# One core, two layers with attention and experts: the helpers of attention placed in other steps, so that the PSUM bank they share has gaps

## The chip, the core and the metric

One core of a Trainium2 chip. The time is that of one execution on the device, in microseconds (us). The engines are TensorE (PE, with its weight loads PEld), VectorE (DVE), ScalarE (ACT), GpSimd (POOL) and SyncE (SP), which issues nearly all DMAs here. Each engine works through its own instructions in order, and they wait for each other by semaphores alone.

## The reference

Activations are (4, 512, 128) in float32. Six sublayers follow each other, each with a layer norm in front:

```python
x = x + 0.5 * _L0_ffn_ref(_layernorm(x), ...)    # F0: 16 experts of 64, top 4 of 2 groups, plus a shared one
x = x + _L0_attn_ref(_layernorm(x), ...)         # AT: 16 heads of 8, causal
x = x + 0.5 * _L0_ffn_ref(_layernorm(x), ...)    # F1: the weights of F0
x = x + 0.5 * _L1_ffn_ref(_layernorm(x), ...)    # M0: 8 experts of 512, top 1, capacity 256
x = x + _L1_attn_ref(_layernorm(x), ...)         # RG: a gated linear recurrence
x = x + 0.5 * _L1_ffn_ref(_layernorm(x), ...)    # M1
```

In attention, `q`, `k`, `v` are projections of the normed x, `scores = q k^T / sqrt(8)` plus a causal mask, then softmax, the sum over `v`, and the output projection.

## The kernel before

All work is written out by hand: for each stage ("pre", "f0", "at", "f1", "m0", "rg", "m1") a loop over steps, and a table `side` that says which side operations stand in which step (`put` and `front`). Each engine's program walks the same steps (`besides`), so the table sets the order on every engine. PE's order is the list `plan_pe`.

**The stage "at"** has 160 units (`NU`): 4 batches by 4 groups of 4 heads (`g` = 0 to 15, four to a batch) by the 10 causal tile pairs of 128x128. Step i holds, on PE, P1 of unit i (scores of the four heads, 128x512, for the row maximum), then the side operations of the step, then P2 of unit i - 17 (`P_LAG`; scores again, transposed, with the maximum taken off), and in four steps of ten the product with v of 20 steps before (PV, `V_LAG`; steps that end in 3, 6, 8 and 9). DVE takes the tile maximum of P1 (L886), ACT the exp of P2 (L633), POOL zeroes the upper half of diagonal tiles (L532). P1 and P2 write the six banks `SL` in turn (`slot`): each waits until the unit six places before it is read. The stage has 180 steps. In the ffn stages "f0" and "f1", of 36 units and 38 steps, a step holds six 128x512 matmuls of `up` and eight 128x128 ones of `dn`.

**The side operations**, with the engines that they go through:
- S: statistics of the layer norm on DVE, then the power on POOL (`power`, L509). A: the normalisation on DVE (L784). T: four transposes on PE into bank `MB` (L1158), copied by ACT (`hi`, L607), the rest taken by DVE (`lo`, L797)
- Q, K: three matmuls each into `MB` (L1140 to L1142), ACT copy, DVE rest (L931); then SP writes six arrays of 256 KB to DRAM (`rows_out`, L404), from which the operands of the batch's four groups are loaded. V: twelve matmuls, ACT copy (L655), which from the third batch on waits until the `va` buffer has been used (PV of the batch two before)
- M: when a group's ten maxima are there, one transpose of them (L1236), ACT copy (L666); SP sends the row (`max_in`, L431) to the operand of P2
- OT: four transposes of a group's sums (L1294; the sums are copied by ACT, L697), DVE divides (L938, L940). FT: four transposes of a batch's heads (L1300), ACT copy, DVE rest (L945). PO: the output projection, added to x on DVE (L949)
- R, r0 to r4, W: the ffn's router. R goes through `MB` to a sigmoid on ACT, r0 to r4 are small DVE operations, W transposes the weights of the experts through `MB`

All of these that write PSUM write one bank, `MB`, which is bank 7 and lies outside the ring. `free_bank` lets the k-th user of `MB` in PE's order start only when the one before it has been read out (`misc_free`), which is ACT's copy for M and V, DVE's second read for T, Q, K and FT, DVE's division for OT.

**The table** is set in the loop below the heading "at". A shift says in which step the first of a name stands and `every` how far apart they are; negative steps fall into "f0" (three to a step), those from 180 on into "f1" (two to a step). Within a step the order is that of the tuple, and what `front` puts comes after.

**SP's order** in "at" is, per group: the operands of P1 of the next group (`first_scores_in`, waits for P1 of the group before it), `max_in` of the group before, `second_scores_in`, and after groups 1, 5 and 9 `rows_out` of the next batch.

Of the kernel before, what the change touches and what calls it, by code (L numbers as in the profile page):

```python
# [14 lines left out]
B, S = 4, 512  # L15
# [4 lines left out]
HG = NH // 4  # L20
# [23 lines left out]
ST_F0, ST_AT, ST_F1, ST_M0, ST_RG, ST_M1 = range(6)  # L44
# [5 lines left out]
UN = len(K_UNITS)  # L50
# [5 lines left out]
def build(nc, x_in, wup, wdn, proj, w1, w2, vecs, bias0, b2, consts, out):  # L56
    ctx = ExitStack()
    with ctx:
# [163 lines left out]
        NG, NU, NF = B * HG, UN * B * HG, NK * B  # L222

        P_LAG, V_LAG = 17, 20
# [3 lines left out]
        def put(key, i, *op):  # L228
            side.setdefault((key, i), []).append(op)

        def front(key, i, st, b, steps):
            for n, name in steps:
                put(key, i + n, name, st, b)


        L0_FRONT = [(-1, "S"), (0, "A"), (1, "T"), (2, "R"), (3, "r0"), (4, "r1"), (5, "r2"), (5, "r3"), (6, "r4"),
                    (7, "W")]
# [9 lines left out]


        for i in range(-40, NU + V_LAG + 20):
            for name, every, shift, count in (("S", UN * HG, -34, B), ("A", UN * HG, -30, B), ("T", UN * HG, -28, B),  # L250
                                              ("Q", UN * HG, -26, B), ("K", UN * HG, -25, B), ("V", UN * HG, -22, B),
                                              ("M", UN, UN + 2, NG), ("OT", UN, V_LAG + 12, NG),
                                              ("FT", UN * HG, V_LAG + 45, B), ("PO", UN * HG, V_LAG + 48, B)):
                n, rest = divmod(i - shift, every)
                if rest == 0 and 0 <= n < count:
                    if i < 0:
                        put("f0", NF + 2 + i // 3, name, ST_AT, n)
                    elif i < len(STEPS):
                        put("at", i, name, ST_AT, n)
                    else:  # L260
                        put("f1", (i - len(STEPS)) // 2, name, ST_AT, n)
        front("at", NU - 60, ST_F1, 0, [(3 * n, name) for n, (_, name) in enumerate(L0_FRONT)])

        def weighs_at(s, i):
            if s or i >= 14:
# [41 lines left out]
        for key, count in KEYS:  # L307
            for i in range(count):
# [17 lines left out]
                if key == "at":  # L326
# [3 lines left out]
                    g, n = divmod(i - V_LAG, UN)  # L330
# [11 lines left out]
        at = {op: i for i, op in enumerate(nmisc)}  # L342
# [1134 lines left out]
```

## Time and profile before

| | |
|---|---|
| median of 3 runs | 647.01 us (643.46 to 650.44) |
| the profiled execution | 644.97 us, its span 643.2 us |
| PE busy | 539.6 us, 84% of the span |
| DVE busy | 415.3 us, 65% |
| ACT busy | 249.9 us, 39% |
| POOL busy | 218.9 us, 34% |
| mean granted clock of TensorE | 0.932 |

Times of single instructions below come from the profiled execution, in us from the start of its span. "Busy" of PE is modelled: matmuls overlap, so where PE is full, the distance from start to start says more than the duration. The idle time in brackets in the timeline is that of the engine just before the instruction, and the arrow names what ended it.

### The profile page before, as it was taken

The page shows a single profiled execution, that of the slowest core. Times are in us where ns is not written, and L with a number is a line of the kernel's source. Part 1 is how long each engine was busy: PE and PEld are TensorE (multiplying, and loading weights), DVE is VectorE, ACT ScalarE, POOL GpSimd, SP SyncE. Part 2 cuts the span into 40 slices and gives each one's busy share as a digit, 9 for nine tenths or more (in the row PEclk, how much of TensorE's full clock was granted, in tenths as well). Part 3 has the DMA queues.
Part 4 walks back from the last instruction along what each step waited for, and adds up shares of the span by engine and source line. Part 5 has one row for each costly group of instructions (what it writes and reads, how often), then busy time and mean ns, then how long its engine had stood idle before and what let it go on. Part 6 is the DMA issues. An engine that isn't in the chain of part 4 may idle for free. (4 is left out here: it accounts for less than half of the span.)

```text
span 643.2 us, 9616 instructions
## 1 busy us (share of the span) xinstructions
PE 539.6 (84%) x3287; PEld 384.0 (60%) x3287; DVE 415.3 (65%) x1239; ACT 249.9 (39%) x439; POOL 218.9 (34%) x239
## 2 busy tenths in 40 slices
PE   5757998986997997899998989888988996676893
PEld 3636987764444443554544878777847954355593
DVE  5658776356775676778743786877555736585481
ACT  4233242221663554566566344442312305520130
POOL 2007444321221122212223443637450641227244
PEclk8888999986998999999999998889998999875998
DMA  8984133513331521522234240405012130111300
GB/s 288 379 209 132 37 132 101 177 30 121 101 98 40 153 61 48 167 64 68 77 123 176 120 150 3 140 26 155 12 43 71 39 91 1 33 34 47 79 27 30
DMA packets 45328, 62.46 MB, mean 97 GB/s; under 512 B 5890, under 2 KB 22816, under 8 KB 45024
## 3 DMA queue, kind: packets, MB, share of 16 engines
q1 hardware_dynamic: 43232, 58.02, 29.0%
q0 software_dynamic: 2048, 3.83, 1.8%
q8 instruction: 26, 0.43, 0.3%
q14 instruction: 22, 0.18, 0.1%
HBM read 40.77 MB, written 15.07 MB: 87 GB/s over the span
## 5 line engine op out<-in xcount | busy, mean ns | idle before, releaser
L886 DVE TENSOR_REDUCE tile_max<-ps 128x4 f32<-128x512 f32 x160 | 104.4, 685 | 34.2 <-PE ps L1258 18.2
L624 ACT ACTIVATE sil<-ps 128x512 f32<-128x512 f32 x72 | 43.0, 597 | 96.9 <-PE ps L1142 95.1
L633 ACT ACTIVATE arena_f<-ps 128x512 f32<-128x512 f32 x112 | 62.2, 598 | 40.2 <-PE ps L1271 39.7
L1271 PE MATMUL ps<-arena_r,krow 128*128 128x512 f32 x160 | 72.6, 463 | 0.5 <-ACT arena_f L633 0.4
L1255 PE MATMUL ps<-arena_r,qrow 128*128 128x512 f32 x160 | 71.2, 459 | 1.3 <-DVE xs L878 1.1
L1402 PE MATMUL ps<-maskb,identb 128*128 128x512 bf16 x247 | 61.4, 410 | 6.6 <-ACT mgb L599 5.2
L1140 PE MATMUL ps<-xh,wuh 128*128 128x512 f32 x144 | 65.4, 454 | 1.6 <-DVE act L873 1.5
L1215 PEld LDWEIGHTS ps<-wds,act 128*128 128x128 f32 x384 | 53.8, 206 | 12.1 <-POOL act L524 7.7
L1215 PE MATMUL ps<-wds,act 128*128 128x128 f32 x384 | 54.6, 291 | 7.1 <-POOL act L524 7.1
L1142 PE MATMUL ps<-xl,wuh 128*128 128x512 f32 x144 | 59.9, 416 | 0.0
L1141 PE MATMUL ps<-xh,wul 128*128 128x512 f32 x144 | 59.4, 412 | 0.0
L509 POOL TENSOR_TENSOR xs<-veps,mhalf 128x4 f32<-128x4 f32 x24 | 24.9, 1037 | 97.3 <-DVE veps L777 96.7
L524 POOL TENSOR_TENSOR act<-act,xf 128x512 f32<-128x512 f32 x28 | 36.6, 1307 | 57.1 <-DVE act L873 57.1
L873 DVE TENSOR_TENSOR act<-sil,ps 128x512 f32<-128x512 f32 x48 | 32.8, 684 | 34.9 <-ACT sil L624 34.4
L1255 PEld LDWEIGHTS ps<-arena_r,qrow 128*128 128x128 f32 x160 | 32.0, 201 | 34.2 <-DVE tile_max L886 18.6
L607 ACT CAST xh<-ps 128x512 fp32r<-128x512 f32 x24 | 14.1, 586 | 93.2 <-PE ps L1158 93.2
L1402 PEld LDWEIGHTS ps<-maskb,identb 128*128 128x128 bf16 x247 | 25.3, 104 | 38.0 <-issue 7.6
L1158 PE MATMUL ps<-cst,xn 128*128 128x128 f32 x96 | 16.8, 303 | 34.8 <-DVE xn L784 32.3
L532 POOL TENSOR_SCALAR_AFFINE_SELECT arena_f<-arena_f 128x512 f32<-128x512 f32 x32 | 20.3, 634 | 73.5 <-ACT arena_f L633 73.5
L532 POOL TENSOR_SCALAR_AFFINE_SELECT pt_b<-pt_b 128x512 f32<-128x512 f32 x32 | 20.3, 635 | 72.8 <-ACT pt_b L633 72.8
L784 DVE TENSOR_SCALAR xn<-xs 128x128 f32<-128x128 f32 x96 | 36.8, 464 | 4.4 <-POOL xs L509 4.4
L540 POOL DMA_INDIRECT disp<-xs,idx_s x32 | 31.9, 998 | 12.5 <-issue 7.3
(201 smaller groups left out, 1152.7 us busy)
## 6 DMA issues: line engine op xcount, KB each, us to landing
xf<-cw_rows SPq DMA_DIRECT2D x44, 256.0 KB, 3.6
cwb_own<-cw_rows SPq DMA_DIRECT2D x20, 256.0 KB, 3.7
arena_r<-qrow SPq DMA_DIRECT2D x2, 2048.0 KB, 17.7
arena_f<-in_w SPq DMA_DIRECT2D x2, 2048.0 KB, 10.0
qrow<-q_rows SPq DMA_DIRECT2D x16, 192.0 KB
arena_r<-k_rows SPq DMA_DIRECT2D x64, 48.0 KB
krow<-k_rows SPq DMA_DIRECT2D x16, 192.0 KB
arena_r<-q_rows SPq DMA_DIRECT2D x64, 48.0 KB
```

The lines of the kernel that those rows point to most:

```text
L532: pool.affine_select(out=d, in_=d, compare_op=ALU.is_ge, fill=0.0, base=0, pattern=[[0, 4], [1, P]], channel_multiplier=-1).then_inc(tri_d ...
L624: sc.activation(sil[:, n % 2, :], GU[n % 2][:, 0, :], ACT.Silu).then_inc(silu_done, 1)
L633: sc.activation(pt[k][:, :, P * (t - k):P * (t - k) + P], src, ACT.Exp, scale=DH ** -0.5).then_inc(exp_done, 1)
L784: ins = v.tensor_scalar(tile(st, b, j), x[:, 0:P], x[:, R_MEAN:R_RSTD], x[:, R_RSTD:ROW], ALU.subtract, ALU.mult)
L886: v.tensor_reduce(tile_max[g % 2][:, t, k, :], src, X, ALU.max).then_inc(max_done, 1)
L1140: pe.matmul(dst, ah, bh, start=start, stop=False)
L1141: pe.matmul(dst, al, bh, start=False, stop=False)
L1142: return pe.matmul(dst, ah, bl, start=False, stop=stop)
L1215: ins = pe.matmul(YF[b % 2][:, P * j:P * j + P], slot_of(s, i)[:, P * j:P * j + P], wds[:, (k - 1) % NK, :], start=(k == 0 and j == 0), st ...
L1255: ins = pe.matmul(dst, qrow[g % 2][:, P * q:P * q + P], kz[g % 2][:, :, P * k:P * k + P], start=True, stop=(k < q))
L1271: pe.matmul(dst, krow[g % 2][:, P * k:P * k + P], qz[g % 2][:, :, P * t:P * t + P], start=True, stop=True).then_inc(p2_done, 1)
L1402: pe.matmul(SL[0], identb[:, :], maskb[:, :].unsqueeze(1).broadcast_to([P, 4, P]), start=True, stop=True)
```

## The change

Only places in the table change. In the loop, the shifts of S, A, T, Q, K, V, OT, FT and PO; M stays. The router of the next ffn's first batch (T, R, r0 to r4, W and their S and A) had a place every three steps from step 100 on and gets a list of its own: S 94, A 97, T 98, R 108, r0 109, r1 110, r2 111, r3 113, r4 115, W 118 (before: S 100, A 103, T 106, R 109, r0 112, r1 115, r2 118, r3 121, r4 124, W 127).

```diff
@@ -247,10 +247,10 @@
         for i in range(-40, NU + V_LAG + 20):
-            for name, every, shift, count in (("S", UN * HG, -34, B), ("A", UN * HG, -30, B), ("T", UN * HG, -28, B),
-                                              ("Q", UN * HG, -26, B), ("K", UN * HG, -25, B), ("V", UN * HG, -22, B),
-                                              ("M", UN, UN + 2, NG), ("OT", UN, V_LAG + 12, NG),
-                                              ("FT", UN * HG, V_LAG + 45, B), ("PO", UN * HG, V_LAG + 48, B)):
+            for name, every, shift, count in (("S", UN * HG, -38, B), ("A", UN * HG, -35, B), ("T", UN * HG, -32, B),
+                                              ("Q", UN * HG, -30, B), ("K", UN * HG, -23, B), ("V", UN * HG, -21, B),
+                                              ("M", UN, UN + 2, NG), ("OT", UN, V_LAG + 15, NG),
+                                              ("FT", UN * HG, V_LAG + 48, B), ("PO", UN * HG, V_LAG + 50, B)):
@@ -259,7 +259,8 @@
-        front("at", NU - 60, ST_F1, 0, [(3 * n, name) for n, (_, name) in enumerate(L0_FRONT)])
+        front("at", NU - 60, ST_F1, 0, [(-6, "S"), (-3, "A"), (-2, "T"), (8, "R"), (9, "r0"), (10, "r1"), (11, "r2"), (13, "r3"),
+                                        (15, "r4"), (18, "W")])
```

For the first batch of attention, which falls into "f0", the steps are: before S 26, A and T 28, Q and K 29, V 30; after S 25, A 26, T 27, Q 28, K 30, V 31. For the last group and batch, in "f1": before OT 1, FT 2, PO 4; after OT 2, FT 4, PO 5.

## Rows read from the trace of the kernel before

**Rows 1.** Windows, two of the attention stage (start:end, length, busy per engine, clock, DMA)
```profile
200.00:250.00 50.00, 43.98 (x278) 23.07 (x271) 33.96 (x67) 26.38 (x51) 11.08 (x17) 1.00 0.32 96
250.00:300.00 50.00, 45.64 (x294) 24.88 (x293) 37.96 (x102) 29.05 (x54) 10.48 (x16) 1.00 0.31 90
```
**Rows 2.** Groups of instructions, 120 to 400 us: busy, mean ns, idle before and releaser
```profile
L886 DVE TENSOR_REDUCE tile_max<-ps 128x4 f32<-128x512 f32 x160 | 104.4, 685 | 34.2 <-PE ps L1258 18.2 <-PE ps L1255 15.9
```
**Rows 3.** PE's waits by releaser, 150 to 370 us (total, times, longest)
```profile
PE ps L1294 <- ACT mrow L666: 7.5, 14, 1.1
PE ps L1236 <- DVE xl L797: 4.2, 3, 1.4
PE ps L1158 <- DVE ol_ L945: 2.5, 2, 1.6
...
PE ps L1140 <- DVE q_lo L931: 1.9, 3, 0.7
...
PE ps L1286 <- POOL pt_b L532: 1.1, 3, 0.4
...
PE ps L1271 <- ACT arena_f L633: 0.4, 1, 0.4
```
**Rows 4.** Timeline of PE around two steps: start, duration, instruction, idle before it
```profile
235.06 0.27 PE L1236 MATMUL ps<-cst,mpad 128*128 128x128 f32 x1
235.68 0.66 PE L1294 MATMUL ps<-cst,pair 128*128 128x128 f32 x4 [0.35 <-ACT mrow L666]
236.09 0.48 PE L1271 MATMUL ps<-arena_r,krow 128*128 128x512 f32 x1
...
247.01 0.63 PE L1158 MATMUL ps<-cst,xn 128*128 128x128 f32 x4 [1.12 <-DVE xn L784]
249.04 0.33 PE L1236 MATMUL ps<-cst,mpad 128*128 128x128 f32 x1 [1.40 <-DVE xl L797]
...
252.34 0.39 PE L1140 MATMUL ps<-xh,pjh 128*128 128x512 f32 x1
...
253.03 0.40 PE L1271 MATMUL ps<-arena_r,krow 128*128 128x512 f32 x1
...
254.59 0.50 PE L1140 MATMUL ps<-xh,pjh 128*128 128x512 f32 x1 [0.70 <-DVE q_lo L931]
```
**Rows 5.** Timeline of PE, end of the first ffn stage: T0 and K0
```profile
110.92 0.63 PE L1158 MATMUL ps<-cst,xn 128*128 128x128 f32 x4 [1.63 <-DVE xn L784]
...
115.92 0.50 PE L1140 MATMUL ps<-xh,pjh 128*128 128x512 f32 x1 [1.40 <-DVE q_lo L931]
```
**Rows 6.** Timelines of PE and DVE, the first 18 attention steps
```profile
138.35 0.47 PE L1255 MATMUL ps<-arena_r,qrow 128*128 128x512 f32 x1 [1.15 <-DVE xs L878]
...
148.88 0.96 PE L1158 MATMUL ps<-cst,xn 128*128 128x128 f32 x4 [4.27 <-DVE xn L784]
...
157.55 0.63 PE L1271 MATMUL ps<-arena_r,krow 128*128 128x512 f32 x1
...
139.24 4.39 DVE L886 TENSOR_REDUCE tile_max<-ps 128x4 f32<-128x512 f32 x7 [1.24 <-PE ps L1258]
```
**Rows 7.** Windows of 4 us, the one behind batch 2's waits
```profile
196.00:200.00 4.00, 3.55 (x16) 1.91 (x16) 1.29 (x4) 1.45 (x3) 0.00 (x0) 0.60 0.01 2
```
**Rows 8.** Timeline of PE: FT1, and T of the next ffn
```profile
267.94 0.60 PE L1300 MATMUL ps<-cst,pair 128*128 128x128 f32 x4
...
269.94 0.66 PE L1158 MATMUL ps<-cst,xn 128*128 128x128 f32 x4 [0.94 <-DVE ol_ L945]
```
**Rows 9.** Timelines of SP and PE, and the landing times of the rows of `max_in`
```profile
123.93 1.61 SPq L409 DMA_DIRECT2D arena_r<-k_rows  x4
...
213.76 0.55 SPq L431 DMA_DIRECT2D arena_r<-mrow  x1
...
219.18 0.40 PE L1271 MATMUL ps<-arena_r,krow 128*128 128x512 f32 x1
...
DMA to landing us min/median/max: 1.8/1.8/4.6
```

## The prediction

> **What bounds the kernel now.** I first cut the span into windows [rows 1]. The change touches the attention stage (about 138 to 345 us), the last third of the feed-forward stage ahead of it and the first steps of the one behind. In 200 to 300 us TensorE (PE) is busy 44 and 46 us of each 50, VectorE (DVE) 34 and 38, ScalarE (ACT) 26 and 29. So PE sets the pace. The groups of instructions agree: 160 tile maxima on DVE take 104.4 us, and the PE work of the same 160 steps is two 128x512 matmuls, masks and the PV sums [rows 2]. Three such matmuls hold PE 0.69 us (252.34 to 253.03), 0.23 each [rows 4]. The ring of six score banks lets P1 run three steps ahead, so short DVE or ACT delays cost PE nothing, and what PE itself waits for costs its full length.
>
> Then I listed PE's waits from 150 to 370 us [rows 3]. Nearly all are of one kind: an operation that writes bank MB (bank 7) stands right behind another user of MB, and PE, which works in order, waits until ACT, or ACT and then DVE, has emptied it. The timeline shows the price of one [rows 4]. M starts at 235.06, OT behind it at 235.68, 0.62 later. OT's four transposes hold PE 0.41 (P2 starts at 236.09), about 0.10 each, so M, one product of that size, should hold it 0.13 at most; 0.49 us are lost where the row says 0.35 idle. The rule for the rest: lost = idle + 0.15 behind transposes, + 0.25 behind 512-column matmuls.
>
> **What the change does to the order.** I worked out both step tables. Before: M and OT share each step 10g+2, T joins them at steps 12, 52, 92; A is two steps ahead of T; Q and K are neighbours (14/15, 54/55, 94/95); in the ffn stage A0, T0 share step 28 and Q0, K0 share step 29. After, modulo 40: S and M 2, A and OT 5, T 8, Q 10, M 12, OT 15, K 17, V 19, M 22, OT 25, FT 28, PO 30, M 32, OT 35. No instruction is added or dropped, so PE's work stays the same and only waits can change. Terms (us, minus is gain):
>
> 1. *OT behind M.* 7.5 us in 14 waits [rows 3], + 14 x 0.14: **-9.5**. OT now comes three steps after M, which is over 3 us (207 us for 180 steps) against the 0.5 us that M's copy takes.
> 2. *T behind A, M behind T, K behind Q, batches 2 and 3* (b = 1 is in term 4). Two each of 1.12, 1.40 and 0.70 idle (batch 3's are [rows 4]; batch 2's differ by 0.01) = 6.4, + 6 x 0.2: **-7.6**. New in their place: M two steps after Q. Q to K start takes 2.25 us when waiting [rows 4]; between Q and M lie 0.71 of Q and five or six matmuls of 0.23, 1.9 together, so 0.35 remains, twice: **+0.7**.
> 3. *Ffn stage.* T0 waits 1.63 for A0's DVE work, K0 waits 1.40 for Q0 [rows 5]; + 0.2 each: **-3.4**. S0 moves to step 25 and A0 to 26; a step there is six matmuls of 0.23 and eight of 0.10 to 0.11, 2.3 us of PE against one product of 0.7 on DVE, so DVE has room. T0, Q0, K0, V0 are then one or two such steps apart, against the 1.6 us that a release takes. K0 goes one step later, so SP's rows_out(0), and behind it two weight loads and the first operand loads, move some 1.5 us later. The first key loads are issued at 123.93, and P1(0) at 138.35 waits for DVE's add (`xs`), not for them [rows 6, 9]: hidden by about 10 us.
> 4. *Steps 0 to 17.* Here PE has only P1 and DVE is the bound: tile maxima follow each other every 0.63 us (seven in 4.39). PE waits 4.27 for A1 because T1 at step 12 needs it, then 1.40, then 0.52, at a lowered clock, and P2(0) starts at 157.55 [rows 6] (the 0.52 and the two 0.70 of term 2 are the 1.9 in 3 of [rows 3]). New, run forward by the same durations: DVE units 0 to 2, S1 (1.4), units 3 to 5, A1 (1.1) to 145.5; T1, hi, lo to 148.1; Q1 free at 150.9, M at 151, K1 at step 17 about 153.6 to 155.1, P2(0) 155.1, with K1 done as before. **-2.4**. Ends: 0 if the clock stays low longer, -3.5 if DVE alone set it (18 units, S, A, two lo).
> 5. *POOL.* power(S) at steps 46 and 86 stood ahead of the last diagonal of a group; PE waited 0.4 twice for pt_b (1.1 in 3, [rows 3]). At steps 42 and 82 it is two steps clear: **-1.0**.
> 6. *V.* From the third batch on, ACT's V copy (step 58) waits for the PV of step 59, and the exps queued behind it wait too; PE then waits 0.4 for an exp [rows 3]. V at 59 halves the block: **-0.5**.
> 7. *The first batch of the next ffn.* T' stood one step behind FT: 0.94 and 1.56 idle [rows 3, 8]. The first goes: **-1.1**. The second, after step 180, becomes T' behind OT15 in one step: about 1.3 left: **-0.3**. New: R' now shares step 108 with FT. FT to T' is 2.00 us start to start [rows 8], in which FT (0.36, four transposes) and two matmuls (0.5) hold PE; R' has none of these two between, so all but FT's own 0.36 is lost: **+1.6**. New: K3 and A' at 97, T' at 98, V3 at 99. In the list K3 stands ahead of A', so DVE does K's lo (done 1.4 us after K's end: Q to K start 2.25 less 0.85 of Q itself, [rows 4]) and then A' (1.1). PE has 0.47 of other work: 2.0 idle, 2.3 lost, and V3 behind T' 0.1: **+2.4**.
> 8. *Router on DVE.* r0 to r4 shrink from steps 112-124 to 109-115. The window that holds them has 4 us more DVE work than its neighbour [rows 1]. Seven steps give DVE about 0.4 us spare each (a step is some 1.1 us, a tile maximum and its share of the rest 0.7) and the ring three steps more. I take **+0.7**; ends 0 and +3.
> 9. *Clock.* After batch 2's waits (1.13, 1.40, 0.34) PE's granted clock was 0.60 over 196 to 200 [rows 7], that is mostly 1.2 instead of 2.4 GHz: 3.8 us of work at half speed, **-1.9**. After batch 3's equal waits (247 to 250 us) it did not fall (1.00 over both windows of [rows 1]), so the new 2 us wait at step 98 may or may not bring one stretch back: half of 1.9, **+0.9**.
>
> Sum: 9.5 + 7.6 + 3.4 + 2.4 + 1.0 + 0.5 + 1.4 + 1.9 = 27.7 gained, 0.7 + 4.0 + 0.7 + 0.9 = 6.3 given back: **-21.4**. The profiled execution took 644.97 us (span 643.2), so its counterpart is 623.6; the median of the runs shown is 2.04 us above it, so the forecast is 647.0 - 21.4 = **625.6**. Behind step f1 5 nothing is reordered, and it shifts as a block: the later DMAs are issued on semaphores of work that shifts too.
>
> As to term 9, the Trainium skill (TensorE: Matmul & The Clock Gate, "A second HAM failure mode: psum-queue depth-cycling") tells of a kernel that cycled through PSUM banks and whose small idles between matmul groups sent the clock back and forth. By that rule every group's wait risks a low stretch and the gain would be larger; the trace agrees once in the middle of the stage (0.60) and otherwise not, so the sum takes only that one.
>
> **Rivals.**
> *A. The waits are only handed on.* For: MB still has 16 x 2 + 24 users, the packed places 97-99 and 108-112 lose 4 us by my own count, and each loss there delays DVE too. If the new waits cost double (8 more), the clock falls after them (+2) and the start gives nothing (+2.4), the gain is 9 to 13: **636**. Against: outside these places every gap is 1.9 us or more against 1.6 needed.
> *B. Nothing changes.* PE's waits would be hidden if ACT or DVE were the bound behind them. Against: DVE's maxima idled 34.2 us for PE [rows 2] and ACT is busy for little over half [rows 1]; only in steps 160 to 179, where P1 is done and an exp a step remains, is ACT near its limit (one 1.0 us wait of term 1 may be worth 0). **645**.
> *C. More.* The clock stays high from step 17 on, and term 4 reaches its end: **617**.
> *D. Slower.* SP works in order: rows_out(b) waits for K's lo, and behind it stand the next operands and max_in(g), without which P2 of the group cannot start. K moves from step 55 to 57. Now max_in is issued at 213.76, lands some 2.2 us later, and the group's first P2 runs at 219.18 [rows 9]. second_scores_in ahead of rows_out waits for step 56 anyway and takes 2 us, so K's lo (about step 58) is there in time and P2 keeps some 2 us in hand. It becomes a wait when max_in lands over 2 us later, and decides the sign when over 9 us later in each of three batches; the longest from issue to landing is 4.6 us, the median 1.8 [rows 9]. **655**.
> The Trainium skill (Trainium Kernel Development and Optimization, "Key Constraints") says that all queues' DMAs share the same 16 engines and interleave. That would make the max row slower behind rows_out's 1.5 MB; here it cost 0.4 us (2.2 for 1.8).
>
> **How the numbers follow.** Likeliest, 620 to 631: 0.66. C: 0.09. A: 0.16. B: 0.06. D: 0.03. The range leaves out half of C, a third of A, B and D: 618 to 637. About 1% is what a measurement of this kernel can tell from no change, 6.5 us. Faster by over 1% (below 640.5): the likeliest, C and nearly all of A, 0.90; within: 0.07; slower: 0.03.
>
> **What would show it.** PE's waits: the row OT <- mrow gone (step 1); M <- xl and K <- q_lo gone, a small M <- q_lo left (2); nothing ahead of T0 and K0 in the ffn stage (3); P2(0) about 2.4 us nearer to P1(0) (4); R' <- ol_ about 1.5 and T' <- xn about 2 (7); P1 <- tile_max under 1 near step 114 (8); a granted clock of 1.0 in the windows from step 20 on (9). The stage from P1(0) to the last PV 207 us before, about 189 after. Wrong if P2 waits for mx_in, if the granted clock falls for over 10 us, or if a wait of over 3 us stands at step 98.

## The result and the profile after

| | before | after |
|---|---|---|
| median, us | 645.9 (4 runs, 643.46 to 650.44) | 625.79 (4 runs, 624.04 to 628.62) |
| profiled execution, us | 644.97 | 625.73 |
| its span, us | 643.2 | 624.0 |
| ratio of the times | | 0.968 (95% interval 0.963 to 0.973) |

The changed kernel is 3.2% faster. Its median lies 0.2 us from the forecast of 625.6. That closeness is luck. The profiled execution was forecast at 623.6 and took 625.73. The forecast also started from the three-run median of 647.0; against the 645.9 of the four runs here the gain is 20.1 us, not 21.4. And the stretches below miss by up to 4.9 us, one way and the other.

The page after: PE's line, the granted clock in 40 slices (tenths), and the group of [rows 2] (line numbers are one higher than before in what follows the table):

```profile
PE 534.6 (86%) x3287; PEld 381.5 (61%) x3287; DVE 413.8 (66%) x1239; ACT 250.0 (40%) x439; POOL 219.1 (35%) x239
...
PEclk9987999988999997999999999999989999775997
...
L887 DVE TENSOR_REDUCE tile_max<-ps 128x4 f32<-128x512 f32 x160 | 104.3, 685 | 36.1 <-PE ps L1259 19.1
```

PE's waits from 150 to 370 us, the same view and stretch as [rows 3] (total, times, longest):

```profile
PE ps L1159 <- DVE xn L785: 4.4, 3, 2.4
PE ps L1159 <- DVE pair L941: 2.0, 1, 2.0
PE ps L1141 <- DVE ol_ L946: 1.4, 1, 1.4
PE ps L1183 <- DVE cwx L862: 1.0, 2, 0.8
PE ps L1141 <- DVE k_lo L932: 0.6, 1, 0.6
PE ps L1256 <- DVE tile_max L887: 0.5, 2, 0.4
PE ps L1237 <- DVE q_lo L932: 0.5, 2, 0.3
...
PE ps L1287 <- POOL pt_b L533: 0.4, 1, 0.4
PE ps L1272 <- DMA arena_r<-mrow: 0.4, 1, 0.4
```

The row that led [rows 3], OT behind M's copy with 7.5 us in 14, is gone, and so are M behind T's lo and K behind Q's. What is left is mostly new: T' behind A' (2.35), R' behind FT (1.40), W behind the router's DVE work (0.83), and in the ffn stage T' behind OT (2.05). Two small ones are new at steps 17 to 19: the first P2 waits 0.37 for the row of maxima that a DMA brings, and V behind K waits 0.60. (A prime marks the operations of the next ffn's first batch.)

To see where the time went I took the starts of five landmarks from PE's timeline: W of the last ffn batch (before any moved step), P1(0), P2(0), the end of the last PV, the end of the span.

| stretch, us | before | after | difference | forecast |
|---|---|---|---|---|
| start to W | 101.84 | 102.85 | +1.0 | 0 |
| W to P1(0) (ffn tail) | 36.51 | 33.44 | -3.1 | -3.4 |
| P1(0) to P2(0) (steps 0 to 17) | 19.20 | 15.29 | -3.9 | -2.4 |
| P2(0) to last PV | 187.87 | 177.43 | -10.4 | -15.3 |
| last PV to the end | 297.78 | 294.99 | -2.8 | -0.3 |
| span | 643.2 | 624.0 | -19.2 | -21.4 |

These are differences of one execution each. Nothing moved ahead of W, and yet W came at 100.38 to 103.53 us over the kernels of the experiments below, so a us or two in a long stretch means little.

And the distances from M to M in the attention stage:

| from M to M | what lies between | before | after |
|---|---|---|---|
| 2 to 3 | M and OT alone | 10.21 | 9.64 |
| 6 to 7 | M and OT alone | 10.21 | 9.67 |
| 3 to 4 | T of batch 2; after also Q | 13.97 | 11.16 |
| 4 to 5 | Q, K, V of batch 2; after K, V | 16.18 | 11.71 |
| 7 to 8 | T of batch 3; after also Q | 13.98 | 11.18 |
| 8 to 9 | Q, K, V of batch 3; after K, V and A', T' | 14.34 | 19.07 |
| 9 to 10 | FT, PO, R' | 15.54 | 15.15 |
| 10 to 11 | router on DVE; after also W | 11.23 | 11.99 |

The first five rows improve much as worked out (the low clock of [rows 7] was in 4 to 5). The last three are where the next ffn's router was packed in. There the timeline of PE after shows this:

```profile
238.18 0.39 PE L1272 MATMUL ps<-arena_r,krow 128*128 128x512 f32 x1
238.41 0.40 PE L1256 MATMUL ps<-arena_r,qrow 128*128 128x512 f32 x1
241.16 0.63 PE L1159 MATMUL ps<-cst,xn 128*128 128x128 f32 x4 [2.35 <-DVE xn L785]
...
248.99 0.63 PE L1256 MATMUL ps<-arena_r,qrow 128*128 128x512 f32 x1
249.42 0.63 PE L1272 MATMUL ps<-arena_r,krow 128*128 128x512 f32 x1
...
259.22 0.28 PE L1141 MATMUL ps<-wuh,xh 128*128 128x16 f32 x1 [1.40 <-DVE ol_ L946]
```

and the windows of 4 us over it (the clock is the third number from the right):

```profile
240.00:244.00 4.00, 2.84 (x17) 1.57 (x17) 2.90 (x7) 1.09 (x2) 0.17 (x1) 0.77 0.98 314
244.00:248.00 4.00, 4.00 (x23) 2.99 (x21) 0.95 (x2) 0.29 (x1) 0.00 (x0) 0.50 0.45 138
248.00:252.00 4.00, 4.00 (x11) 2.49 (x10) 2.08 (x3) 3.08 (x7) 0.64 (x1) 0.50 0.00 0
252.00:256.00 4.00, 4.00 (x28) 1.79 (x27) 2.76 (x6) 2.13 (x5) 0.63 (x1) 0.95 0.01 2
```

T' waited 2.35 us, and behind the wait the granted clock was at its lower level for about 10 us: a 512-column matmul starts 0.43 us behind the one before (248.99 to 249.42) and not 0.23 (238.18 to 238.41). Before, this stretch showed 1.00 [rows 1] and the low one was at 196 to 200 [rows 7].

### The profile page after: what moved, and what is told of

It reads as the page before. It is cut to its first block and busy times, and to the rows that moved or that the text cites. A ratio compares the mean times of both kernels' runs of the same rounds, so it can differ in the third digit from the quotient of the medians.

```text
span 624.0 us, 9616 instructions
## 1 busy us (share of the span) xinstructions
PE 534.6 (86%) x3287; PEld 381.5 (61%) x3287; DVE 413.8 (66%) x1239; ACT 250.0 (40%) x439; POOL 219.1 (35%) x239
## 5 line engine op out<-in xcount | busy, mean ns | idle before, releaser
L634 ACT ACTIVATE arena_f<-ps 128x512 f32<-128x512 f32 x112 | 62.4, 598 | 25.8 <-PE ps L1272 25.6
L1216 PEld LDWEIGHTS ps<-wds,act 128*128 128x128 f32 x384 | 52.0, 200 | 11.8 <-POOL act L525 7.7
L1216 PE MATMUL ps<-wds,act 128*128 128x128 f32 x384 | 53.0, 284 | 7.1 <-POOL act L525 7.1
L1272 PEld LDWEIGHTS ps<-arena_r,krow 128*128 128x128 f32 x160 | 30.9, 196 | 8.4 <-issue 3.4
```

Of the source, the lines that this page charges most:

```text
L634: sc.activation(pt[k][:, :, P * (t - k):P * (t - k) + P], src, ACT.Exp, scale=DH ** -0.5).then_inc(exp_done, 1)
L1216: ins = pe.matmul(YF[b % 2][:, P * j:P * j + P], slot_of(s, i)[:, P * j:P * j + P], wds[:, (k - 1) % NK, :], start=(k == 0 and j == 0), st ...
L1272: pe.matmul(dst, krow[g % 2][:, P * k:P * k + P], qz[g % 2][:, :, P * t:P * t + P], start=True, stop=True).then_inc(p2_done, 1)
```

## The experiments

Times are medians. Each run was compared with the kernel before on the same chip; the ratio with its 95% interval is what can be compared between runs. What is said of waits, stretches and clock comes from one profiled execution of each kernel, so whether a low stretch stands in every execution is not known. "Stage" is P1(0) to the last PV, "tail" what follows to the end of the span.

### Each half of the change alone, and the change without its router list

The kernel before with OT, FT and PO alone moved:

```diff
-("OT", UN, V_LAG + 12, NG), ("FT", UN * HG, V_LAG + 45, B), ("PO", UN * HG, V_LAG + 48, B)
+("OT", UN, V_LAG + 15, NG), ("FT", UN * HG, V_LAG + 48, B), ("PO", UN * HG, V_LAG + 50, B)
```

> The kernel before with OT, FT and PO alone at their new steps; all else as before. Theory (terms 1 and 7 of the prediction): the 14 waits of OT for M's copy (7.5 us idle, 9.5 us lost) go, the wait of T' behind FT at step 106 (1.1) goes and R' behind FT (about 0.6) comes: 10 us less than the kernel before, some 636. The waits of T, M behind T, K behind Q and the low clock behind batch 2 stay. Rival (waits are handed on): under 5 us less.

Measured: 639.04 us, ratio 0.987 (0.982 to 0.992), 8.7 us less than the 647.75 of the kernel before, where 10 was expected. The groups with M and OT alone took 9.64 to 9.66 us as in the full change, but PE's waits (150 to 370 us) show a new row:

```profile
PE ps L1158 <- DVE pair L940: 3.1, 2, 2.0
PE ps L1294 <- DVE k_lo L931: 2.8, 2, 1.4
```

I had overlooked that step 55, where OT went, still held K. There OT waits 1.40 twice for K's DVE read, more than the 0.34 that each of the two had waited behind M (the first row is T', once behind OT at step 106 and once in the ffn stage). So part of the wait really is handed on when one half moves without the other: M4 to M5 grew from 16.18 to 17.28 us and M8 to M9 from 14.34 to 16.92, and the stage shrank by 4.6 only. Here batch 3's waits of 1.12 and 1.40 were followed by a low stretch too (0.61 over 248 to 252 us), which the kernel before did not show.

The kernel before with S, A, T, Q, K and V alone moved:

```diff
-(("S", UN * HG, -34, B), ("A", UN * HG, -30, B), ("T", UN * HG, -28, B),
- ("Q", UN * HG, -26, B), ("K", UN * HG, -25, B), ("V", UN * HG, -22, B),
+(("S", UN * HG, -38, B), ("A", UN * HG, -35, B), ("T", UN * HG, -32, B),
+ ("Q", UN * HG, -30, B), ("K", UN * HG, -23, B), ("V", UN * HG, -21, B),
```

> The kernel before with S, A, T, Q, K and V alone at their new steps. Theory: terms 2 (6.9), 3 (3.1 as measured in the changed kernel), 4 (3.9 as measured), 5 (1.0), 6 (0.5) and 9 (1.9): 17 us less than the kernel before, some 629. OT's 14 waits of 0.35 to 1.1 stay. If the low clock behind batch 2 came from its 2.5 us of waits, no window from 170 to 230 us shows less than 1.00; if it comes by chance, it may stand anywhere. Rival (waits are handed on): under 9 us.

Measured: 630.68 us, ratio 0.975 (0.969 to 0.980), 17.1 us less. W to P1(0) 33.43 and P1(0) to P2(0) 15.11, as in the full change, so terms 3 and 4 are this half's. No window from 170 to 230 us had a lowered clock, and none from 148 to 336 us was below 0.96. OT's waits stayed:

```profile
PE ps L1294 <- ACT mrow L666: 7.3, 14, 1.1
```

The full change with the router's list at its old places:

```diff
-[(-6, "S"), (-3, "A"), (-2, "T"), (8, "R"), (9, "r0"), (10, "r1"), (11, "r2"), (13, "r3"), (15, "r4"), (18, "W")]
+[(3 * n, name) for n, (_, name) in enumerate(L0_FRONT)]
```

> The changed kernel with the next ffn's router list put back (S' 100, A' 103, T' 106, R' 109, r0 to r4 every third step, W 127). The changed kernel waits 2.35 us at T' (step 98), has a granted clock of 0.50 for some 9 us after it, 1.40 at R', 0.55 at P1 for maxima and 0.83 at W. Theory: the list costs 1.6 + 2.4 + 0.7 as predicted and 4 to 5 more of low clock that the 2.35 us wait sets off; without it the kernel is 7 to 9 us faster than the changed one, some 618, ratio to the kernel before 0.956. Rival: the low clock after step 98 is not caused by that wait; then 4 us faster, some 622, with a low stretch somewhere else in the stage.

Measured: 619.86 us, ratio 0.959 (0.952 to 0.965). M8 to M9 took 11.73 us (19.07 in the changed kernel), the stage 184.37 (192.72), and no window of the stage past 148 us was below 0.95. So the new router list costs 8.4 us of the stage; of the medians it costs 5.9, less than the 7 to 9 expected, and the intervals of the two ratios overlap (0.963 to 0.973 for the changed kernel). At its old place T' waits nearly as long, behind OT's division, but here no low stretch followed:

```profile
248.19 0.66 PE L1158 MATMUL ps<-cst,xn 128*128 128x128 f32 x4 [1.90 <-DVE pair L940]
```

The two halves alone gave 25.8 together, both with the old list, and this kernel gives 27.9.

### The router where there is room

```diff
-[(-6, "S"), (-3, "A"), (-2, "T"), (8, "R"), (9, "r0"), (10, "r1"), (11, "r2"), (13, "r3"), (15, "r4"), (18, "W")]
+[(-28, "S"), (-25, "A"), (-22, "T"), (-20, "R"), (-17, "r0"), (-14, "r1"), (-11, "r2"), (-7, "r3"), (0, "r4"), (18, "W")]
```

> The changed kernel with the router's list in free places before batch 3's helpers: S' 72, A' 75, T' 78, R' 80, r0 83, r1 86, r2 89, r3 93, r4 100, W 118. Theory: every wait of the list goes (T' stands three steps behind A' and OT, R' two behind T', W three behind OT), and the clock stays high: 9 to 11 us faster than the changed kernel, some 616, ratio to the kernel before 0.953. Rival (the low clock is not set off by the wait at step 98): 5 us faster, some 621.

Measured: 618.61 us, ratio 0.958 (0.951 to 0.964): 7.2 us under the changed kernel's 625.79, short of the 9 to 11 expected. M8 to M9 11.71. What the list did to batch 3's T instead, in PE's timeline:

```profile
229.84 0.66 PE L1159 MATMUL ps<-cst,xn 128*128 128x128 f32 x4 [0.63 <-DVE pair L941]
...
232.78 0.47 PE L1256 MATMUL ps<-arena_r,qrow 128*128 128x512 f32 x1 [0.23 <-DVE tile_max L887]
```

r0, r1 and r2 at 83 to 89 stood on DVE among S, A and T of batch 3; OT's division, with the small router operations, two maxima and the normalisation ahead of it, came late, and T waited for it: M7 to M8 took 13.80 against 11.18.

### What lowers the clock

A' one step earlier:

```diff
-[(-6, "S"), (-3, "A"), (-2, "T"), ...
+[(-6, "S"), (-4, "A"), (-2, "T"), ...
```

> The changed kernel with A' at step 96 instead of 97, so that on DVE it no longer stands between K3's release of the bank and T'. In the changed kernel the pair M8 to M9 takes 19.07 us against 11.73 where no router operation stands between (the run with the old router list). Theory: T' at step 98 waits about 1.3 us instead of 2.35, and with it goes the low clock of 242 to 253 us: M8 to M9 takes 13 to 14 us, the kernel is 5 to 6 us faster than the changed one, some 620. Rival (the low clock comes with the time or by chance, or any wait of over 1 us brings it): M8 to M9 falls by 1 us only, some 624.5.

Measured: 626.70 us, ratio 0.971 (0.963 to 0.979), not faster than the changed kernel. The wait at T' was 1.81, now for K's read, M8 to M9 16.20 and the stage 189.98 (192.72 before this edit). But the tail took 299.22 against 294.99. Here the low clock stood at 240 to 244 (0.57), then 256 to 264, behind R', and 332 to 336, behind T' in the ffn stage.

Matmuls put into the wait, which change no dependence:

```diff
                 free_bank(("T", st, b))
+                if (st, b) == (ST_F1, 0):
+                    for _ in range(4):
+                        pe.matmul(MB, identb[:, :], maskb[:, :].unsqueeze(1).broadcast_to([P, 4, P]), start=True, stop=True)
                 pe.wait_ge(ln_xn, L + 1)
```

> The changed kernel with four 128x512 matmuls in PE's wait at step 98: into the bank itself, after K3 has released it and before T', which still waits for A'. They fill about 0.9 of the 1.1 us in which PE waits for A' alone; T' starts no earlier than before. Adds work only. Theory (PE's idle time in the 2.35 us wait is what lowers the clock): no 4 us window from 236 to 260 shows under 0.95, M8 to M9 takes 14 to 15 us instead of 19.07, 4 to 5 us faster than the changed kernel, some 621. Rival (the clock falls for another reason): low windows stay, the time is that of the changed kernel, 625 to 627.

Measured: 626.28 us, ratio 0.971 (0.963 to 0.978). Here the added matmuls stand in the wait, between K3 and T':

```profile
234.34 0.50 PE L1141 MATMUL ps<-xh,pjh 128*128 128x512 f32 x1 [0.22 <-DVE pair L941]
...
236.72 1.04 PE L1159 MATMUL ps<-maskb,identb 128*128 128x512 bf16 x4 [0.94 <-DVE k_lo L932]
238.04 0.66 PE L1162 MATMUL ps<-cst,xn 128*128 128x128 f32 x4 [0.29 <-DVE xn L785]
```

In the stage the theory held: T' came 3.70 us behind the start of K3 (3.79 in the changed kernel), so T' was as late as before, M8 to M9 fell from 19.07 to 15.33, and the windows there stayed at 1.00. So about 3.7 of the 19.07 us are the price of the low clock. In the whole it did not hold. The clock was low behind two later waits, R' (1.40 us) and the ffn stage's T' (2.04), behind which the changed kernel shows 1.00:

```profile
236.00:240.00 4.00, 3.00 (x19) 1.32 (x19) 3.23 (x8) 1.52 (x3) 0.64 (x1) 1.00 0.91 281
240.00:244.00 4.00, 4.00 (x31) 2.84 (x30) 2.52 (x6) 1.58 (x4) 0.00 (x0) 1.00 0.72 215
...
252.00:256.00 4.00, 4.00 (x24) 2.22 (x24) 0.09 (x1) 2.47 (x4) 0.00 (x0) 0.69 0.00 0
256.00:260.00 4.00, 4.00 (x30) 2.77 (x29) 3.64 (x15) 1.98 (x4) 0.00 (x0) 0.88 0.34 98
328.00:332.00 4.00, 3.48 (x11) 2.90 (x12) 1.72 (x4) 0.59 (x1) 1.26 (x1) 0.58 0.99 422
```

Stage 189.24 (-3.5), tail 298.75 (+3.8). One comparison is telling. T' of the ffn stage has the same wait in the changed kernel (2.05 us, clock 1.00 after it) and here (2.04, clock 0.58 after it):

```profile
328.52 1.05 PE L1162 MATMUL ps<-cst,xn 128*128 128x128 f32 x4 [2.04 <-DVE pair L941]
```

The other traces say the same. T' at step 98 waits 2.35 us in three kernels (the changed one and two of the runs below: the last OT moved, and OT one step behind M), and in all three the clock was low for 7 to 10 us behind it. The ffn stage's T' waits 2.04 or 2.05 in six kernels and was followed by a low stretch in two (this one and the one with A' earlier), R' waits 1.40 in five and was followed by one in four, all but the changed kernel.

So an idle wait of 1.4 to 2.4 us makes a low stretch possible, not certain. That the filled wait pushed the fall on to later waits is not shown: R' had its low stretch also in kernels where the one behind T' at step 98 was still there. Nor does DMA traffic explain the falls: above, 215 GB/s go with 1.00, and in [rows 7] 2 GB/s with 0.60.

### The last OT, and both repairs

```diff
-                        put("f1", (i - len(STEPS)) // 2, name, ST_AT, n)
+                        put("f1", 1 if name == "OT" else (i - len(STEPS)) // 2, name, ST_AT, n)
```

> The changed kernel with the last OT at step 1 of the next ffn stage instead of 2, where it stood ahead of T' in one step. Theory: PE's wait at T' there (2.05 us behind OT's division) goes, one under 0.5 us may be left: 1.5 to 2 us faster than the changed kernel, some 624. Rival (DVE, which has the normalisation of the batch before that division, sets T' anyway): the wait is handed on to the normalisation, 625 to 626.

Measured: 627.31 us, ratio 0.971 (0.963 to 0.979), above what either expected. The rival's mechanism was right: the wait is handed on to the normalisation, which stands ahead of that division on DVE, and 1.5 of the 2.05 us stay.

```profile
PE ps L1159 <- DVE xn L785: 1.5, 1, 1.5
```

The half us won did not show in the time. The low stretch behind step 98 was here again, a little longer, with M8 to M9 at 19.65 us, and a second one followed R':

```profile
240.00:244.00 4.00, 2.84 (x14) 1.52 (x14) 2.71 (x7) 1.09 (x2) 0.17 (x1) 0.60 0.97 321
244.00:248.00 4.00, 4.00 (x21) 3.24 (x22) 1.15 (x3) 0.00 (x0) 0.00 (x0) 0.50 0.43 133
...
260.00:264.00 4.00, 4.00 (x27) 1.89 (x26) 1.15 (x4) 2.88 (x5) 0.00 (x0) 0.66 0.07 13
```

With that edit, and the router's r0 to r4 at 91, 94, 96, 100 and 103:

> Both repairs together: the router's list at S' 72, A' 75, T' 78, R' 80, r0 91, r1 94, r2 96, r3 100, r4 103, W 118, and the last OT in step 1 of the next ffn stage. Unlike the run with the early list, r0 to r2 no longer stand among batch 3's S, A and T on DVE (there 0.63, 0.40 and 0.23 of waits came back at steps 88 to 90). Theory: some 1.5 us faster than the early list for DVE and 1.5 to 2 for the ffn stage: some 615.5, ratio to the kernel before 0.951. Rival: DVE's extra work at 91 to 103 lands on K and V of batch 3 instead, some 618.

Measured: 617.92 us, ratio 0.958 (0.951 to 0.966), no different from the early list alone. K3 at step 97 waited 1.36 us for an OT division that stood behind r1 and r2 on DVE; M8 to M9 13.70. The rival was right again, in mechanism and size: DVE's extra work landed on the helper next to it.

Last, still with the last OT at step 1: r0 to r4 at 101, 104, 107, 111 and 113, and S and A of the ffn stage's second batch at steps 170 and 174:

```diff
+[(-28, "S"), (-25, "A"), (-22, "T"), (-20, "R"), (1, "r0"), (4, "r1"), (7, "r2"), (11, "r3"), (13, "r4"), (18, "W")]
...
-            front("f1", NK * (b - 1) + (b == 1), ST_F1, b, L0_FRONT)
+            front("f1", NK * (b - 1) + (b == 1), ST_F1, b, L0_FRONT[2 * (b == 1):])
+        front("at", NU + 10, ST_F1, 1, [(0, "S"), (4, "A")])
```

> The early list with the small router operations moved off batch 3's busy steps (r0 101, r1 104, r2 107, r3 111, r4 113), the last OT in step 1 of the next ffn stage, and S and A of that stage's second batch at steps 170 and 174 of attention, where DVE has nothing but divisions. In the run before this (r0 to r2 at 91 to 96) K3 waited 1.36 us at step 97 and M8 to M9 took 13.70 against 11.7 without router work, and T' in the ffn stage waited 1.5 us for its normalisation. Theory: both waits go, M8 to M9 takes 11.7 to 12.0, the ffn stage's first T' waits under 0.3: 3 to 3.5 us faster than that run, some 614.5, ratio to the kernel before 0.950. Rival (what is gained in the stage is given back as low clock behind another wait, as in the run with the filled wait): the stage is shorter by 2 us, the rest longer, some 617.5.

Measured: 615.25 us (6 runs), ratio 0.951 (0.947 to 0.956): the lowest median, 10.5 us under the changed kernel's. Its interval lies clear of the changed kernel's and overlaps with those of the early list and of the run before this. M8 to M9 11.71, T' in the ffn stage waits under 0.4, stage 183.31, tail 294.43. One wait came in return, 0.71 us for a maximum near step 105. PE's longest waits from 98 to 360 us (the longest of all, 2.9 us, is T1 at step 8):

```profile
PE ps L1160 <- DVE xn L786: 5.2, 4, 2.9
PE ps L1238 <- DVE q_lo L933: 1.2, 3, 0.7
...
PE ps L1257 <- DVE tile_max L888: 0.7, 1, 0.7
...
PE ps L1160 <- DVE pair L942: 0.4, 1, 0.4
```

### How large must a gap be

```diff
-("OT", UN, V_LAG + 15, NG)
+("OT", UN, V_LAG + 13, NG)
```

> The changed kernel with OT one step behind M instead of three. M's copy is one ACT operation of 0.25 us, released some 0.5 us after M; a step is at least 0.47 us of PE work. Theory (what counts is the release time of the user ahead, not a number of steps): PE waits at OT for M's copy under 0.15 us per group, except where ACT is behind (M5, M9, M10, M15, up to 0.6): within 2 us of the changed kernel, some 626.5. Rival (two to three steps are needed): 0.35 us and more in each of 14 groups, 5 us slower, some 631.

Measured: 627.08 us, ratio 0.968 (0.962 to 0.974), the same as the changed kernel's. A group with M and OT alone took 9.72 or 9.73 us against 9.64 to 9.67, and OT waited for M's copy twice in the stage, no longer 14 times:

```profile
PE ps L1295 <- ACT mrow L667: 1.2, 2, 0.8
```

So a gap of three steps is not needed here. M is released after one short ACT copy, and one step of PE work covers that in all groups but two (0.40 and 0.77 us). Not quite for nothing: M3 to M4 and M7 to M8 took 11.62 us for 11.16 and 11.18, with T now 0.16 us behind its normalisation.

## Why the prediction was right, and where not

The direction held, the median lay 0.2 us from the forecast by luck, and the mechanism (PE loses what it waits for the shared bank, and gaps of enough PE work remove it) held in most terms. Two steps were mis-sized: the first 18 steps, and the low clock behind the wait at step 98. Point by point:

1. *OT behind M.* Forecast 0.49 us for a group; measured 0.54 to 0.57 (10.21 to 9.64 or 9.67). The row of [rows 3] is gone.
2. *T, M, K of batches 2 and 3.* M3 to M4 fell by 2.81 and M7 to M8 by 2.80; by the terms 2.85 was expected (OT 0.5, T behind A 1.3, M behind T 1.6, POOL 0.5, less Q's own 0.7 that moved in and its new wait, 0.35). The small new wait of M behind Q came as forecast, 0.24 to 0.27 for 0.35.
3. *Ffn stage.* 3.07 for 3.4; T0 kept 0.34 of its wait.
4. *Steps 0 to 17.* **Missed by 1.5 us in size:** -3.9 for -2.4, outside the term's own end of -3.5. The order of events was right (T1, Q1, M, K1, P2(0)), with a wait of 2.92 for A1 where there had been 4.27, but the clock was back at 1.00 before Q1's matmuls had ended (windows of 1 us: 0.69 over 146 to 147, 1.00 from 147 on), where I had kept it low to step 17. In the run with OT alone nothing moves in these steps, and they took 18.03 for 19.20 us with less of them at the low clock, so the clock alone is worth over 1 us there.
5. *POOL and V (terms 5, 6).* pt_b 0.4 in one instead of 1.1 in three; the wait of 0.4 for an exp is gone.
6. *Router list and its clock (terms 7 and 9).* **This step failed in size.** The waits were as worked out: T' 2.35 for 2.0, R' 1.40 for about 1.5. What they set off was not. Term 9 gave the new wait at step 98 an even chance of one stretch worth 1.9 us, 0.9 in the sum. It brought one stretch, but of some 10 us, and it cost 3.7: M8 to M9 took 19.07, and 15.33 with the same T' at a clock of 1.00 in the run with the filled wait. The other 3.6 us over the 11.73 without the list are the waits (2.4 forecast) and T' itself, whose four transposes hold PE 0.4 and stand elsewhere in that kernel. So the clock alone accounts for 2.8 of the 4.9 us by which P2(0) to last PV missed. Over the whole stage the clock gave nothing back: summed over windows of 1 us, what it lacks of 1.00 is 8.4 us before and 8.2 after, where terms 4 and 9 had counted on less.
7. *Router on DVE (term 8).* 0.7 forecast; maxima 0.55 and W, which I had not named, 0.83.
8. *The ffn stage's T'.* 1.3 forecast, 2.05 measured: OT's division stood on DVE behind the normalisation and a product. The tail nevertheless gained 2.8, and its windows lack 21.9 us of full clock in sum where they lacked 25.1. I had forecast 0.3, and the rest is chance as far as the runs show: over the kernels here the tail took 294.4 to 299.4 us.

Rival A (the waits are only handed on) was right in its places, 97 to 99 and 108 to 112, and in the run that moved OT alone, but the whole was 20 us faster, so it did not decide. Against it I had said that every gap outside the packed places is long enough; V at step 19, two steps behind K, waited 0.60 all the same. D (the max row comes late) showed itself once: P2(0) waited 0.37 us for it. B is excluded by the result. Of C one half came, the gain in steps 0 to 17, and the other half, a clock that stays high, did not.

Of the three signs that I had named for being wrong, two touched. P2 did wait for the row of maxima, for 0.37 us, and the granted clock was low for about 10 us, just at the bound that I had set. The third, a wait of over 3 us at step 98, did not come (2.35).

The sentence of the Trainium skill that the prediction weighed (TensorE: Matmul & The Clock Gate, "A second HAM failure mode: psum-queue depth-cycling": small idles between matmul groups send the clock back and forth) bears on the clock term. The traces agree with it in part. Waits of 1.4 to 2.35 us were often followed by a low stretch. OT's 14 short ones were not: in the run that moved S to V alone they stand as before, and no window from 148 to 336 us was below 0.96. What I had too small was the length of one stretch, not the number of stretches.

What stays open: why the clock falls behind one wait of 1.4 to 2 us and not behind an equal one. No run here separates that. Only the one behind step 98 was tested by filling it, and in one profiled execution.

## What to carry to other kernels

When several engines share one buffer in order, list its users with their release times (here 0.5 us for one short copy, 1.4 to 1.6 for a copy and a second read on another engine) and put that much of the waiting engine's own work between them. Measure it in time, not in steps, and count the order on the releasing engine too: in several runs here the release that came late was a division or a second read queued behind unrelated work on DVE. When such waits are moved to one place they add up, and with the lowered clock behind it one wait can cost more than twice its length (here 2.35 us, and 3.7 for the clock).

## What the hardware showed that I had not expected

- One wait of 2.35 us was followed by some 10 us at 1.2 GHz, worth 3.7 us beyond the wait itself. In the kernel before, two equal pairs of waits (1.12 and 1.40 us) were followed by a low stretch once and by none the other time; in the run that moved OT alone, both times.
- With 0.9 us of that wait filled with matmuls the clock stayed up there, and low stretches stood behind two later waits; the stage was 3.5 us shorter and the rest 3.8 longer.
- Stretches with the same instructions in the same order differed between kernels by 1.2 us (steps 0 to 17) and by 4.2 us (the tail, 294.99 in the changed kernel and 299.22 with A' one step earlier), with the low-clock windows in different places.
